# A graph layer in two stages: the residual x copied to out in DRAM ahead, node results added by a GpSimd DMA, GpSimd's gathers and scatters in fours

**Profile.** How to read it: one execution, slowest core, us unless ns; L and a number is a source line. 1 busy time by engine, 2 the same in 40 slices (tenths; PEclk the granted TensorE clock), 3 DMA queues, 4 the chain that set the end, 5 groups by cost and what they waited for, 6 DMA issues and landing times.

```text
span 6299.3 us, 124983 instructions
## 1 busy us (share of the span) xinstructions
PE 5759.1 (91%) x41800; PEld 2777.4 (44%) x41800; DVE 5628.6 (89%) x8428; ACT 2602.4 (41%) x4301; POOL 5483.4 (87%) x2629
## 2 busy tenths in 40 slices
PE   4888888888859999999999999999999999999999
PEld 4888887878842323333332333323233333323232
DVE  4777776767649999999999999999999999999999
ACT  3555554555523333343434333333333333333333
POOL 4777777777759999999999999999999999999998
PEclk7999998898979999999999999999999999999999
DMA  7555544444457777777777777777777777777775
GB/s 274 98 93 94 96 91 90 90 88 90 91 96 171 167 172 167 175 165 173 168 167 173 166 175 165 174 167 168 173 166 175 166 174 166 169 172 165 175 166 119
DMA packets 521256, 943.14 MB, mean 150 GB/s; under 512 B 232204, under 2 KB 395388, under 8 KB 504972
## 3 DMA queue, kind: packets, MB, share of 16 engines
q1 hardware_dynamic: 319100, 843.97, 57.4%
q0 software_dynamic: 202000, 97.69, 9.1%
HBM read 745.55 MB, written 194.52 MB: 149 GB/s over the span
## 4 chain that ended last, share of the span: by engine, by line
DVE 25%; PE 24%; issue 20%; ACT 1%; DVEq 1%; DMA 0%; SPq 0%; ACTq 0%
DVE P L1036 18%; PE U L1098 8%; PE U L1114 7%; DVE VP L1036 6%; PE ring L1074 3%; PE prep L1160 2%; PE U L1103 2%; PE prep L1161 1%; ACT u L1003 1%; DVEq L1027 0%; DMA v_more<-sum_vectors 0%; DVEq L1012 0%; DVEq L1014 0%; PE U L1146 0%; DMA A<-agg 0%
## 5 line engine op out<-in xcount | busy, mean ns | idle before, releaser
L911 POOL TENSOR_TENSOR G<-s_a,s_more 128x1000 f32<-128x1000 f32 x1200 | 2778.6, 2347 | 34.0 <-DMA s_more<-sum_scalars 34.0
L1036 DVE TENSOR_TENSOR P<-ring,v_ba 128x3000 f32<-128x3000 f32 x800 | 2586.0, 3274 | 36.9 <-PE ring L1074 36.9
L1098 PE MATMUL U<-P,sum_w 128*32 128x500 f32 x9600 | 1472.3, 585 | 129.9 <-DVE P L1036 121.0
L1146 PE MATMUL U<-VP,w_vv 128*32 128x500 f32 x3200 | 1462.5, 584 | 0.0
L1036 DVE TENSOR_TENSOR VP<-ring,v_ba 128x2000 f32<-128x2000 f32 (+1 forms) x800 | 1335.5, 1711 | 61.1 <-ACT ring L976 61.1
L1114 PE MATMUL U<-G,w_ss 128*32 128x500 f32 x9600 | 1243.3, 586 | 0.0
L352 POOL DMA_INDIRECT agg<-total,to_i x400 | 813.7, 2034 | 319.1 <-DMA agg<-total,to_i 184.9
L976 ACT ACTIVATE ring<-v_more 128x1000 f32<-128x1000 f32 x600 | 480.1, 800 | 1252.3 <-DVE P L1036 1240.3
L1074 PE MATMUL ring<-s_a,w_u 64*128 64x500 f32 x1600 | 882.8, 632 | 21.8 <-DVE VP L1036 21.8
L1074 PE MATMUL ring<-s_b,w_u 64*128 64x500 f32 x1600 | 882.8, 632 | 0.0
L1098 PEld LDWEIGHTS U<-P,sum_w 128*32 128x32 f32 x9600 | 356.3, 109 | 1141.7 <-issue 647.0
(11 more groups left out here) (79 smaller groups left out, 7516.3 us busy)
## 6 DMA issues: line engine op xcount, KB each, us to landing
v_more<-sum_vectors SPq DMA_DIRECT2D x400, 562.5 KB, 9.1
s_a<-h_scalars SPq DMA_DIRECT2D x100, 1000.0 KB, 9.8
v_ba<-h_vectors SPq DMA_DIRECT2D x200, 375.0 KB, 5.2
v_ba<-sum_vectors SPq DMA_DIRECT2D x400, 187.5 KB, 5.1
s_more<-sum_scalars SPq DMA_DIRECT2D x600, 125.0 KB, 5.8
sum_vectors<-st SPq DMA_DIRECT2D x600, 62.5 KB, 1.7
agg<-zeros POOLq DMA_DIRECT2D x25, 1262.5 KB, 41.0
xn<-x SPq DMA_DIRECT2D x100, 312.5 KB
```

The lines of the kernel that those rows point to most:

```text
L911: nc.gpsimd.tensor_tensor(G[g % NB][:, :, :], s_a[u][:, j0:j0 + JG, :], s_more[:, k - 1, :].unsqueeze(1).broadcast_to((128, JG, T)), ALU.m ...
L1036: nc.vector.tensor_tensor(out, banks(n).unsqueeze(2).broadcast_to((128, end - first, repeats, T)), b, ALU.mult).then_inc(made, 1)
L1098: return nc.tensor.matmul(to, w, moving, start=False, stop=(at == stops[g] and end))
L1146: ins = nc.tensor.matmul(to, w[:, V * half:V * half + V], moving, start=(n == first_ride and not half), stop=(n == last_ride))
```

**Old kernel.**

| what | value |
|---|---|
| time, median of 3 runs | 6274.24 us (6262.13 to 6291.66) |
| the profiled execution's own time | 6301.39 us |
| its span | 6299.3 us |
| busy share of the span: TensorE, VectorE, ScalarE, GpSimd | 91%, 89%, 41%, 87% |
| indirect scatter of GpSimd (L352), x400 | 2034 ns each |
| indirect gather of GpSimd (L337), x400 | 1273 ns each |
| 400 to 1700 us: GpSimd's L352 waits for the DMA agg<-total,to_i | 151.2 us, 75 times, longest 4.6 us |
| 400 to 1700 us: VectorE's stats L396 waits for the DMA xg<-x,dst_i | 189.9 us, 48 times |
| 3000 to 5000 us: GpSimd's VP additions wait for VectorE (L922, L919) | 68.3 and 46.3 us |

**Reference program.**

```python
h = jnp.maximum(_layernorm(x, axis=-1), 0.0)
# edges: row = src (receives), col = dst (is read)
xj = h[col];  s = xj[:, :64];  v = xj[:, 64:].reshape(e, 32, 3)
m0 = s @ Wm_ss * dist * INV8 + jnp.einsum('eui,ei->eu', v, r_vec) @ Wm_vv * (INV_SQRT3 * INV_SQRT32)
m1 = (s @ Wm_sv)[:, :, None] * r_vec[:, None, :] * INV8 + jnp.einsum('eui,uw->ewi', v, Wm_vs) * dist[:, :, None] * INV_SQRT32
m0 = m0 + s @ Lm_s * INV8
m1 = m1 + jnp.einsum('eui,uw->ewi', v, Lm_v) * INV_SQRT32
agg = jax.ops.segment_sum(msg, row, num_segments=n)
a0 = agg[:, :64];  a1 = agg[:, 64:].reshape(n, 32, 3)
# nodes
u0 = jnp.einsum('nu,nv,uvw->nw', xs, a0, Wu_ss) * INV64 + jnp.einsum('nui,nvi,uvw->nw', xv, a1, Wu_vv) * (INV_SQRT3 * INV32)
u1 = jnp.einsum('nu,nvi,uvw->nwi', xs, a1, Wu_sv) * INV_SQRT2048 + jnp.einsum('nui,nv,uvw->nwi', xv, a0, Wu_vs) * INV_SQRT2048
u0 = u0 + xs @ Lu_s * INV8
u1 = u1 + jnp.einsum('nui,uw->nwi', xv, Lu_v) * INV_SQRT32
return x + h + concatenate([u0, u1.reshape(n, 96)], axis=-1)
```

**Patch.** In the edge stage SyncE's queue copies x to out, DRAM to DRAM, one tile at a time. In the node stage ScalarE copies prep to a tile Y, and GpSimd issues a DMA that adds Y to out in DRAM; the load of x, VectorE's addition and SyncE's store are gone. GpSimd's gathers and scatters go in fours. The node weights are loaded at tile 5 and scaled at tile 7 of the edge stage instead of tile 1. In the node stage the turning of the sums goes from chunk 6 to 7, taking them from 9 to 10, the last step of the tile before from 4 to 7, and the sum of GpSimd's third product from behind chunk 4 to behind chunk 5.

```diff
@@ -237,6 +237,7 @@
     msg_step = sem("edge_msg_step")
     key_step = sem("edge_key_step")
     index_step = sem("edge_index_step")
+    x_copied = sem("x_copied")
     passed = sem("edge_waits_passed")
     passed_dve = sem("edge_vector_waits_passed")
     passed_sp = sem("edge_loads_waits_passed")
@@ -275,6 +276,12 @@
             if not under2(n):
                 sp.wait_ge(hn_ready, n - 1)
             sp.dma_start(xn[u][:, :, :], x_t[n]).then_inc(nodes_in[u], 16)
+
+        x_flat, out_flat = (a.rearrange("n f -> (n f)").rearrange("(t r q) -> t r q", r=16, q=T * D // 16)
+                            for a in (x, out))
+
+        def copy_x(n):
+            sp.dma_start(out_flat[n], x_flat[n]).then_inc(x_copied, 16)
 
         def store_turned(n, u):
             sp.wait_ge(ht_ready, n + 1)
@@ -306,10 +313,11 @@
                 load_nodes(n + 1, 1 - u)
             if runs(n):
                 load(n, u)
-            if isinstance(n, int) and n == 1:
+            if isinstance(n, int) and n == NX + 1:
                 load_node_weights(sp)
             if runs(n - 2):
                 store_turned(n - 2, u)
+                copy_x(n - 2)
 
         for n in range(2 * NX):
             body(n, n % NX)
@@ -320,6 +328,7 @@
             body(n, n % NX)
         for u in range(2):
             sp.wait_ge(ht_stored[u], 16 * 5 * ET // 2)
+        sp.wait_ge(x_copied, 16 * ET)
 
     @block.gpsimd
     def _(pool):
@@ -327,45 +336,41 @@
 
             pool.sem_inc(passed, 1)
 
-        def gather(n, v, half):
-            if half == 0:
-                pool.wait_ge(dst_in[v], (n - v) * (16 // NX) + 16)
-                if not (isinstance(n, int) and n < NX):
-                    pool.wait_ge(h_ready, n - (NX - 1))
-                started()
-            for a in (2 * half, 2 * half + 1):
+        def gather(n, v):
+            pool.wait_ge(dst_in[v], (n - v) * (16 // NX) + 16)
+            if not (isinstance(n, int) and n < NX):
+                pool.wait_ge(h_ready, n - (NX - 1))
+            started()
+            for a in range(SUB):
                 pool.indirect_dma_start(xg[v][:, a, :], None, x,
                                         bass.IndirectOffsetOnAxis(ap=dst_i[v][:, a:a + 1], axis=0))\
                     .then_inc(gathered[v], 16)
 
-        def scatter(n, u, half):
-
-            if half == 0:
-                pool.wait_ge(total_ready, n + 1)
-                pool.wait_ge(index_ready, n + 1)
-                if is0(n):
-                    table_clear(pool)
-                else:
-                    pool.wait_ge(added, n * 16 * SUB)
+        def scatter(n, u):
+
+            pool.wait_ge(total_ready, n + 1)
+            pool.wait_ge(index_ready, n + 1)
+            if is0(n):
+                table_clear(pool)
+            else:
+                pool.wait_ge(added, n * 16 * SUB)
             started()
-            for a in (2 * half, 2 * half + 1):
+            for a in range(SUB):
                 pool.indirect_dma_start(agg, bass.IndirectOffsetOnAxis(ap=to_i[u][:, a:a + 1], axis=0),
                                         total[u][:, a, 0:D], None, compute_op=ALU.add)\
                     .then_inc(added, 16)
 
         for n in range(2):
-            for half in range(2):
-                gather(n, n, half)
+            gather(n, n)
 
         def body(n, v):
             u = v % 2
             if isinstance(n, int) and n < 2:
                 clear_some(pool, n * pieces // 2, (n + 1) * pieces // 2)
-            for half in range(2):
-                if not (isinstance(n, int) and n + 2 >= ET):
-                    gather(n + 2, (v + 2) % NX, half)
-                if not (isinstance(n, int) and n < 3):
-                    scatter(n - 3, 1 - u, half)
+            if not (isinstance(n, int) and n + 2 >= ET):
+                gather(n + 2, (v + 2) % NX)
+            if not (isinstance(n, int) and n < 3):
+                scatter(n - 3, 1 - u)
 
         for n in range(2 * NX):
             body(n, n % NX)
@@ -499,7 +504,7 @@
                 scales_end(n, u)
             if runs(n - 1):
                 keys(n - 1, 1 - u)
-            if isinstance(n, int) and n == 1:
+            if isinstance(n, int) and n == 2 * NX - 1:
                 scale_node_weights(dve)
 
         rounds(dve, body)
@@ -687,7 +692,6 @@
     ring = ctx.enter_context(nc.psum_tensor("ring", [128, 4, 512], F32))
     prep = ctx.enter_context(nc.psum_tensor("prep", [128, 2, 512], F32))
 
-    x_in = [sem(f"x_in{u}") for u in range(2)]
     a_in = sem("a_in")
     h_in = [sem(f"h_in{u}") for u in range(2)]
     s_in = [sem(f"s_in{u}") for u in range(2)]
@@ -701,6 +705,7 @@
     copied = sem("copied")
     passed_sp = sem("node_loads_waits_passed")
     passed_pe = sem("node_matmul_waits_passed")
+    passed_pool = sem("node_output_waits_passed")
     made = sem("made")
     made_g = sem("made_g")
     half_added = sem("half_added")
@@ -712,7 +717,7 @@
     u1_out = sem("u1_out")
     back_ready = sem("back_ready")
     out_made = sem("out_made")
-    stored = sem("stored")
+    stored = [sem(f"stored{u}") for u in range(2)]
     H_LOADS = 16 * (1 + 2)
     h_ready = sem("h_doubled")
     COPIES = 5
@@ -751,9 +756,9 @@
     NG = len(chunks_g)
 
 
-    order_g = ["g", "g", "v", "g", "g", "g", "v", "g", "g", "g", "v", "g", "g", "g", "v", "g"]
-
-    G_AFTER = [1, 2, 4, 5, 7, 9, 10, 12, 13, 14, 16, 18]
+    order_g = ["g", "g", "v", "g", "g", "g", "x", "v", "g", "g", "g", "v", "g", "g", "g", "v", "g"]
+
+    G_AFTER = [1, 2, 5, 6, 7, 9, 10, 12, 13, 14, 16, 18]
     V_AFTER = [3, 8, 13, 19]
     TWO_PARTS = [2, 3]
     W_AFTER = {2: 11, 3: 18}
@@ -783,10 +788,10 @@
 
         return max(m for m, (k, j0) in enumerate(chunks_g) if k == n)
 
-    TURN = 6
+    TURN = 7
     DOUBLE = {13: [0], 14: [1, 2], 18: [3], 19: [4]}
-    TAKE_SUMS = 9
-    BACK, FINISH = 0, 4
+    TAKE_SUMS = 10
+    BACK, FINISH = 0, 7
 
     def tiles(eng, body):
 
@@ -815,11 +820,6 @@
                 sp.dma_start(v_ba[u][V * b:V * b + V, 1:1 + JV, :, :].rearrange("p j c n -> p (j c n)"),
                              hv_rows[t]).then_inc(h_in[u], 16)
             sp.dma_start(s_a[u][0:S, :, :].rearrange("p j n -> p (j n)"), hs_rows[t]).then_inc(h_in[u], 16)
-
-        def load_x(t, u):
-            if not (isinstance(t, int) and t < 2):
-                sp.wait_ge(stored, (t - 1) * 16)
-            sp.dma_start(X[u][:, :, :], x_t[t]).then_inc(x_in[u], 16)
 
         def store_sums(t, u):
             sp.wait_ge(st_ready, t + 1)
@@ -868,13 +868,8 @@
             load_more(t, u)
             load_s_more(t, u, 3)
 
-        def store(t, u):
-            sp.wait_ge(out_made, t + 1)
-            sp.dma_start(out_t[t], X[u][:, :, :]).then_inc(stored, 16)
-
         load_sums(0)
         load_h(0, 0)
-        load_x(0, 0)
         store_sums(0, 0)
         load_sums(1)
         load_rotated(0, 0)
@@ -882,18 +877,13 @@
         def body(t, u, last):
             if not last:
                 load_h(t + 1, 1 - u)
-            if not is0(t):
-                store(t - 1, 1 - u)
             if not last:
                 store_sums(t + 1, 1 - u)
                 if not (isinstance(t, int) and t + 2 >= NT):
                     load_sums(t + 2)
                 load_rotated(t + 1, 1 - u)
-                load_x(t + 1, 1 - u)
 
         tiles(sp, body)
-        store(NT - 1, (NT - 1) % 2)
-        sp.wait_ge(stored, 16 * NT)
 
     @block.gpsimd
     def _(pool):
@@ -926,6 +916,11 @@
             nc.gpsimd.tensor_tensor(vp[:, 0, :, :], vp[:, 0, :, :], vp[:, 2, :, :], ALU.add)\
                 .then_inc(added_v, 1)
 
+        def add_to_out(t, u):
+            pool.wait_ge(out_made, t + 1)
+            pool.sem_inc(passed_pool, 1)
+            pool.dma_start(out_t[t], Y[u][:, :, :], accum_op=ALU.add).then_inc(stored[u], 16)
+
         def body(t, u, last):
             for i, what in enumerate(order_g):
                 n = order_g[:i].count(what)
@@ -933,8 +928,13 @@
                     products(t, u, n)
                 elif what == "v":
                     add_components(t, n)
+                elif not is0(t):
+                    add_to_out(t - 1, 1 - u)
 
         tiles(pool, body)
+        add_to_out(NT - 1, (NT - 1) % 2)
+        for u in range(2):
+            pool.wait_ge(stored[u], 8 * NT)
 
     @block.scalar
     def _(act):
@@ -975,6 +975,13 @@
                 frm = v_more[:, k - 1, c:min(c + 2, C3), :]
             nc.scalar.activation(banks(n), frm, ACT.Copy).then_inc(copied, 1)
 
+        def finish(t, u):
+            act.wait_ge(back_ready, t + 1)
+            if not (isinstance(t, int) and t < 2):
+                act.wait_ge(stored[u], (t - u) * 8)
+            nc.scalar.activation(Y[u][:, :, :], prep[0:R, :, :].rearrange("p b (h f) -> p (b h) f", h=2)[:, :, 0:D],
+                                 ACT.Copy).then_inc(out_made, 1)
+
         take_sums(0)
         for i in range(COPIES):
             double(0, 0, i)
@@ -985,6 +992,8 @@
```

(22 more changed lines are left out.)

**After the run.** The kernel now needs 3.3% less time.

The changed kernel takes 6072.23 us (median of 4, 6069.71 to 6072.6) against 6282.95 us for the kernel before on the same chips; the ratio is 0.9667, 95% interval 0.9638 to 0.9696. In the profiled runs the span went from 6299.3 to 6070.4 us, 228.9 us less. The traces divide it at two marks that both have: GpSimd's first product of the node stage, and the first and last matmul of `back_v`, one per tile of the node stage, so 99 tiles lie between them.

What follows compares the result with a forecast made beforehand. GpSimd's loop was taken to bound the edge stage and VectorE the node stage: 6274 - 150 (edge) - 50 (node) = 6074 us. Predicted 6075 us, 5990 to 6180 us in 8 of 10 cases.

Steps and rivals of the forecast that it cites:

- What bounds the edge stage: Edge stage: GpSimd's loop carries it; with the landing hidden, 15.6 us a tile of GpSimd work is left.
- The size of the landing: Edge stage, between scatters of two tiles: landing about 4.2 us, waits 2.0 us a tile, hidden by 6.3 us of gathers.
- The 0.2 us a tile added to the floor: Edge stage: 15.8 us a tile taken over GpSimd's 15.6, with TensorE close at 14.9 and x's copy loading DMA; 150 us off.
- VectorE as the bound of the node stage: Node stage: VectorE, busy 1983 of 2000 us, bounds it; its addition leaving gives at most 81 us, 50 counted.
- The copy on ScalarE: Node stage: ScalarE, busy 39%, takes the copy up.
- GpSimd's new DMA: Node stage: issue of the adding DMA costs GpSimd 1.3 to 2 us, bringing it close to the new period.
- the slow side: Adding DMA holds GpSimd 5 us or awaits ScalarE; node tile grows 2.5 us, edge gains only 50: 6470 us; slower 0.07.

**Why the prediction was right, and where a step was wrong.**

**The main cause.** The kernel is 3.3% faster (6072 against 6283 us), and about four fifths of it come from one thing: GpSimd issues four gathers of a later tile between the scatters of two tiles instead of two. With that reordering alone the kernel took 6122.7 us against 6290.45 us, 168 us less; with everything but that reordering it took 6266.75 us, 195 us more than the changed kernel. Each tile's scatter-add waits until the one before has landed in DRAM. Before, GpSimd stood idle 2.0 us a tile there (151.2 us in 75 tiles) with two gathers in between; 0.3 us of it is issue, the time between any two of its instructions, and stays. Now four gathers fill 6.5 us there, and no wait for the landing is left. The 1.7 us a tile, with gathers that take 1.24 us instead of 1.27 us each, are the step from 17.3 to 15.5 us.

**What bounds the edge stage: right.** The forecast had GpSimd's loop as the bound, with 15.6 us a tile as its floor. Measured were 15.5 us, all of it GpSimd's gathers, scatters and the 0.3 us between them. The Trainium skill, page "DMA: Bandwidth & Descriptors", section "Anatomy of one DMA — SWDGE (gpsimd) path", has a fixed cost of about 2.0 us for a DMA issued by GpSimd, most of it the receipt of the last write. This trace shows more: 4.2 us from the end of the last scatter's issue to the next scatter's start with nothing else in GpSimd's queue, and the measurement decides. The Trainium skill, page "DMA: Bandwidth & Descriptors", section "Rules for kernel authors", says that an accumulating DMA has to wait for an earlier one on the same bytes; by that rule the wait can be filled but not dropped. No run here shows what dropping it would do.

**The size of the landing: read from one tile.** The forecast took a landing of 4.2 us from one tile and, beside it, waits of 2.0 us a tile; with 3.2 us of gathers in between, 4.2 us would leave only 1.0 us. The tile ahead of it took 6.9 us, and the mean is 5.2 us. Four gathers fill 6.5 us, so the conclusion held, with less room than 4.2 us suggests. In the tile that was read the last issue ends at 1021.8 us and not at 1022.0 us; the 4.2 us are right.

**The 0.2 us a tile added to the floor: wrong, small.** The forecast took 15.8 us a tile, since TensorE at 14.9 us was close and the copy of x loads the DMA engines. Neither cost anything. Without the copy of x the kernel took 6072.57 us, against 6072.23 with it, though the DMA share fell from 0.61 to 0.55. TensorE is at 14.3 us a tile now, at a granted clock of 0.95 instead of 0.91. So the edge stage gave 182 us where 150 were forecast; late node weights and the rest of the change have 3.4 us of that.

**VectorE as the bound of the node stage: wrong in its mechanism, near in size.** The forecast read 1983 busy us of 2000 as VectorE's bound, offered up to 81 us for the addition that leaves it, and counted 50. The stage gave 53 us, 0.54 us a tile. But with VectorE relieved in the same way and the old order of the node stage, the kernel took 6127.7 us and a tile 44.15 us, as before: nothing gained. VectorE's wait for TensorE just grew from 0.37 to 1.10 us, by the 0.73 us it had been given. TensorE works without a gap for 10.96 us from the first matmul that sums a new tile to the two pairs of matmuls that make the source of VectorE's next product, and this stretch is what VectorE waits for. The gain needed the new order too, which puts 8 matmuls of a GpSimd product behind those pairs: the stretch fell to 10.12 us. That these 8 are the part of the new order that counts is read from the traces; the settings were undone together. What the new order gives with VectorE's addition left as it was, was not run, so the 53 us cannot be split; the runs show that the relief alone gives none of them. The forecast did not mention the order; its total was near because a round 50 of 81 was taken, and that is luck.

**The copy on ScalarE: right.** The forecast let ScalarE, 39% busy, take it. With the same copy on VectorE the kernel took 6209.69 us and a tile 44.95 us, 1.34 us more, and GpSimd's queue waited 1.6 us a tile for it.

**GpSimd's new DMA: mis-sized.** It was estimated at 1.3 to 2 us from the indirect DMAs; it took 0.81 us a tile, with no wait in front of it.

**What was left out.** The end of the kernel grew by 6.0 us: after the last matmul back, ScalarE's copy, GpSimd's issue and the landing of the adding DMA stand in a row. From the end of the last DMA's issue to the end of the span are 9.9 us, against 4.9 us behind the plain store of before. The forecast had no term for it.

In sum: 150 + 50 = 200 us were forecast. Between the profiled runs 182 + 53 - 6 = 229 us were found, between the medians 211 us, as the profiled run of before was slower than its median. The sum started from a median of 6274 us where four runs give 6283 us. This start, 9 us too low, and the gain, 11 us too small, cancel, and that 6075 us lies 3 us from 6072 us is luck. Two smaller slips moved nothing: a tile of the node stage takes 44.15 us and not 43.9 us, and the sum for the slow side, 6274 + 250 - 50, is 6474 us and not 6470 us.

**What to carry to other kernels.**

- Where a dependent DMA has to wait for the landing of the one before, measure the time from issue to landing and put that much independent issue work between them; the order within the queue is free to choose, and here 3 us more of it were worth 168 us. Size it by the slower tiles and not by one. Four gathers in between did most of this even when a tile's gathers were split into two pairs, one on either side of its scatters (6092.6 us, 20 us more).
- An engine that is 99% busy need not be the bound alone. Follow its one short wait to the engine named there and see how long that one has worked without a gap: if that stretch closes the loop, taking work off the busy engine only lengthens the wait, until the stretch is shortened too.
- When a step moves to another engine, look at who waits for its result in a queue with other work: a copy of 0.81 us on VectorE cost 1.34 us a tile, and the trace has GpSimd's queue, TensorE and VectorE waiting behind it in turn.

**What the runs showed of the hardware that was not expected.**

- The landing of a tile's scatter-adds, 125 rows each, varied by tile in a steady loop: 4.2 us and 6.9 us from the last issue's end to the next tile's scatter, in two neighbouring tiles. What makes the longer one was not tried.
- The kernels that wait for it vary more from run to run: 6258 to 6318 us in 13 runs of the kernel before and 6248 to 6283 us in 10 runs of the changed kernel with two gathers and two scatters by turns. The kernels whose gathers cover it spread over 3 to 11 us in 4 runs each (the changed kernel 6070 to 6073 us, the reordering alone 6122 to 6125 us, the old node order 6123 to 6134 us).
- A direct adding DMA of 125 x 640 float32 cost GpSimd 0.81 us of issue, less than half of an indirect scatter-add of 125 x 160 (2.03 us).
- Copying 0.32 MB a tile from DRAM to DRAM beside the gathers and scatters had no price that could be measured (6072.57 us without it and 6072.23 us with it), with the DMA engines 0.61 busy. This holds where nothing waits for a landing: with two gathers and two scatters by turns the rest of the change, the copy among it, lost some 23 us by the medians, and no run tells by what.
